# Expert stage: the routing weight and the linear half's limits move off GpSimd

## The chip, the cores and the metric

One Trainium2 chip, eight cores. Each core runs the same program on its own eighth of the batch, and no core waits for another. The time of a run is that of the slowest core, in microseconds (us). Before the change three runs took 619.15, 619.33 and 619.72 us, median 619.33.

## What is computed

The input is `x` of shape (64, 375, 192). Three stages follow each other:

- Pooling. Neighbouring rows are paired, giving 187 tokens of 192 channels per sequence; a softmax over the two, of `2x`, weighs them.
- Attention with 12 heads of 16 channels, on the layer-normalised tokens, with quantised weights, scores and outputs and an integer softmax whose result is a power of two. Its output is added to the tokens.
- A mixture of 16 experts, the stage that the change is in, on the layer-normalised result:

```
t = h * rsqrt(mean(h*h) + EPS) * scale
g = t @ gate_w.T + gate_b
vals, idx = top_k(g, 4);  w = softmax(vals)/4          # full_w: w at the four chosen experts, else 0
x_glu, x_lin = split(t @ w1 + b1)                      # for every expert, 192 + 192 columns
x_glu = min(x_glu, 7);  x_lin = clip(x_lin, -7, 7)
y = (x_glu * sigmoid(1.702 * x_glu) * (x_lin + 1)) @ w2 + b2
out = h + 4 * sum over experts of full_w * y
```

Every expert is computed for every token; the routing weight `full_w` is zero for the twelve that were not chosen.

## The kernel before, in words

A core has 8 sequences, taken two at a time: four **blocks**. A block's 374 tokens stand in 384 columns. Work is written as a software pipeline of **bodies** `k` = -1 to 6 with 24 **steps** `t` each, and every engine walks through all bodies and steps in this order, executing its own instructions strictly in the order written. Engines meet only through semaphores (`Signal`; `x.at(b, i)` is the value that stands for item `i` of block `b`). In body `k` run:

- stage A (pooling, layer norm, projections to q, k, v) of block `k+1`;
- the attention of block `k`, in three groups of four heads. A group takes 8 steps for its front (scores, maximum, shift, quotient) and 8 for its back (sum, reciprocal, power of two, transposition, product with v);
- stage C of block `k-1`: output projection (step 13, `pr0`, `pr1`), residual and layer norm (`c_residual`, step 14), split for the 16-bit products (`c_split`, step 15), transposition (`tT0`, step 16), gate, top four and weights (steps 17 to 20);
- the experts of block `k-2`, started three steps early (`FFN_EARLY`).

The experts are 24 **tiles** of 128 hidden rows by 384 token columns, one per step. `ffn_at(k, t)` says which. For tile `f`:

- TensorE (PE) makes the gate half into `B_G` and the linear half into `B_L` by five products each (line 600).
- ScalarE (ACT) writes the gelu of the gate half to `u` (line 706) and `Relu(x + lift)` of the linear half to `lin` (line 779); `lin` has `LRING` = 3 buffers.
- VectorE (DVE), two steps later (`TILE_LAG`), limits `lin` from above and shifts it (a tensor_scalar, which is recorded at the helper's line 996), then makes `min(u, GLU_MAX) * lin` (line 1265).
- GpSimd (POOL), at the same step, multiplies `u` by the routing weight `wb` (line 863). `wb` holds the weight of the tile's expert on each row, for every token. SyncE (SP) brings it by two DMAs per tile (line 455) from `w_rows` in DRAM, where it stored the 16x384 weights of the block (line 441), after ScalarE had written them to `wTs` (line 772). Six buffers (`WRING`); a load waits until the tile six before it is done (`d_act`).
- PE, four steps later (`Y_LAG`), multiplies `u` by `w2` and adds to `B_Y0`, `B_Y1` (line 627).
- At the end of a block DVE adds these to the residual (`block_out`, lines 1273 and 1274) and SP stores it.

On PE a step is: gate products, the small jobs of stages A and C (`misc_jobs`, they share the bank `B_W`), linear products, the `w2` products, the scores (lines 641, 644), the product with v (658, 659), the transposition of the powers (673 to 684). On ACT a step is: gelu, the small jobs, `Relu` of the linear half, the shift of the scores (line 787, steps 1 and 3 of a group), the scaling of a third of `ee` (line 795, step 2), the square (line 801, step 7), the copies of scores (lines 815, 818), of transposed powers (line 823) and of the product with v (line 829). POOL also scales eight of twelve parts of `ee` (line 895), and DVE's `softmax_power` waits for these. POOL computes the two reciprocal roots of stage C (lines 928 to 937) and the residual for the experts (line 944), which waits for the store of the block two before (`stored`).

DVE's order inside a step is: expert tile, `block_out`, stage A, rounding of q and k, `values`, `attention_out`, stage C, softmax parts, routing weights.

Of the kernel before, what the change touches and what calls it, by code (L numbers as in the profile page):

```python
# [28 lines left out]
COLS = 384  # L29
# [37 lines left out]
def build(nc, a):  # L67
# [3 lines left out]
    with ctx:  # L71
# [46 lines left out]
        lift = sb("lift", [128, 1], f32)  # L118
        patlow = sb("patlow", [128, 1], f32)
# [110 lines left out]
        stored = Signal("stored")  # L230
# [64 lines left out]
        d_lin = Signal("d_lin", TILES)  # L295
# [12 lines left out]
        def runs(b):  # L308
            return 0 <= b < BLOCKS
# [69 lines left out]
        def _(sp):  # L379
# [16 lines left out]
            def store(b):  # L396
                sp.wait_ge(*d_out.at(b))
                for i in range(2):
                    sp.dma_start(a["out"][b * 2 + i, 0:128, :], res[b % 2][:, i, :]).then_inc(stored.sem, 16)
                    sp.dma_start(a["out"][b * 2 + i, 128:TOK, :], res[b % 2][REST_ROWS[i][0]:REST_ROWS[i][1], 2, :]  # L400
                                 ).then_inc(stored.sem, 16)
# [73 lines left out]
            sp.wait_ge(stored.sem, 64 * BLOCKS)  # L475
# [217 lines left out]
        def _(sc):  # L693
            S = nc.scalar

            def body(k, par):
                for t in range(STEPS):
# [10 lines left out]
                    for name, b, _, _ in misc_jobs(k, t):  # L708
# [54 lines left out]
                        elif name == "tT1":  # L763
                            sc.wait_ge(*c_tT_ps.at(b, 1))
                            cp = (par + 1) % 2
                            S.copy(tT[cp][:, 2, :].bitcast(f32), B_W[:, 0:192]).then_inc(c_tT.sem, 1)
                            S.copy(tT[cp][0:64, 3, :].bitcast(f32), B_W[0:64, 0:192]).then_inc(c_tT.sem, 1)
                        elif name == "wT":
                            sc.wait_ge(*c_wT_ps.at(b))
                            cp = (par + 1) % 2  # L770
                            S.copy(wT32[cp][:], B_W[0:EXPERTS, 0:COLS]).then_inc(c_wT.sem, 1)
                            S.activation(wTs[cp][:], B_W[0:EXPERTS, 0:COLS], ACT.Copy, scale=1.0 / WSCALE
                                         ).then_inc(c_wT.sem, 1)
                    if runs(d):


                        sc.wait_ge(*d_l_ps.at(d, f))
                        sc.wait_ge(*d_p.at(d, f - LRING))
                        S.activation(lin[f % LRING][:], B_L[:, 0:COLS], ACT.Relu, bias=lift[:]).then_inc(d_v.sem, 1)  # L779

# [65 lines left out]
        def _(pool):  # L846
# [12 lines left out]
            def tile(b, t):  # L859
                slot = (TILES * b + t) % WRING  # L860
                pool.wait_ge(w_copied[slot].sem, 32 * ((TILES * b + t) // WRING + 1))
                pool.wait_ge(*d_p.at(b, t))
                G.tensor_tensor(u[t % RING][:], u[t % RING][:], wb[slot][:], ALU.mult).then_inc(d_act.sem, 1)  # L863


# [22 lines left out]
            def body(k, par):  # L888
                for t in range(STEPS):
# [7 lines left out]
                    d, f = ffn_at(k, t - TILE_LAG)  # L897
                    if runs(d):
                        tile(d, f)
# [38 lines left out]
                    if t == 15 and runs(k - 1):  # L938
# [3 lines left out]
                        if k - 1 >= 2:  # L942
                            pool.wait_ge(stored.sem, (k - 2) * 64)
# [17 lines left out]
        def _(ve):  # L961
# [14 lines left out]
            V.memset(patlow[:], -PAT_LOW)  # L976
            step(V.memset(lift[:], (LIMIT - 1.0) * WSCALE))
# [281 lines left out]
            def tile(b, t):  # L1259

                ve.wait_ge(*d_v.at(b, t))
                ts(lin[t % LRING][:], lin[t % LRING][:], 2.0 * LIMIT * WSCALE, (1.0 - LIMIT) * WSCALE, ALU.min, ALU.add
                   ).then_inc(d_lin.sem, 1)
                ve.wait_ge(*d_lin.at(b, t))
                V.scalar_tensor_tensor(u[t % RING][:], u[t % RING][:], GLU_MAX, lin[t % LRING][:], ALU.min, ALU.mult  # L1265
                                       ).then_inc(d_p.sem, 1)

# [146 lines left out]
```

## Time and profile before

| | |
|---|---|
| Median of three runs | 619.33 us (619.15 to 619.72) |
| The profiled execution | 619.55 us |
| Its span (core 7, the slowest) | 617.7 us |
| Spans of the eight cores | 612.3 to 617.7 us |
| Mean granted clock of TensorE | 0.974 of full speed on core 7 |
| Medians of the two dies | 614.9 and 614.9 us |

The profile records one execution on the slowest core. "Busy" is the time in which an engine had an instruction running; line numbers are those of the kernel before. In the rows an arrow `<-` between tensors is "out from in", and one after a bracketed time says who ended the idle time. Buffer numbers are left out: `uring` is `u`, `lring` holds `lin` and half of `wb`, `wring` the other half.

### The profile page before, as it was taken

The numbers are of one execution on the slowest core, as the hardware profiler recorded it, in microseconds if no ns is written. First come the engines' busy times: TensorE is split into PE (matmuls) and PEld (weight loads), VectorE is DVE, ScalarE is ACT, GpSimd is POOL, SyncE is SP. The second block draws the span as 40 slices with busy tenths as digits, with TensorE's granted clock in tenths as the row PEclk, the third lists the DMA queues.
The fourth block names the chain that finished last, engine by engine and source line by source line (L and its number), as shares of the span: only waits on it lengthen the run. The fifth ranks groups of instructions, "written<-read, shape, count | busy, mean of one in ns | idle before, by whom it ended". The sixth has DMA issues, their size and how long they took to land.

```text
span 617.7 us, 8176 instructions; the slowest of 8 cores (612.3 to 617.7 us)
## 1 busy us (share of the span) xinstructions
PE 456.2 (74%) x2688; PEld 289.8 (47%) x2688; DVE 469.0 (76%) x744; ACT 336.9 (55%) x668; POOL 288.0 (47%) x285
## 2 busy tenths in 40 slices
PE   0437434549555549999849899984999996999994
PEld 0212211224222215665536566652766774777773
DVE  4433699696999989999998999999898937543331
ACT  0126475937592778767637677763646442434440
POOL 2050284842275373755345336684635723343331
PEclk9999999999999999999979999997999999899998
DMA  4520261110012002111100222111022221034210
GB/s 105 117 70 3 74 220 52 51 52 1 1 51 83 6 24 81 49 43 26 65 23 4 66 71 61 43 41 37 14 67 71 81 61 39 13 83 131 78 38 20
DMA packets 24422, 34.24 MB, mean 55 GB/s; under 512 B 5498, under 2 KB 21818, under 8 KB 24250
## 3 DMA queue, kind: packets, MB, share of 16 engines
q1 hardware_dynamic: 24380, 33.72, 19.3%
q8 instruction: 22, 0.36, 0.2%
q14 instruction: 20, 0.16, 0.1%
HBM read 32.42 MB, written 1.28 MB: 55 GB/s over the span
## 4 chain that ended last, share of the span: by engine, by line
DVE 41%; PE 33%; issue 8%; ACT 6%; POOL 6%; DMA 2%; SPq 2%; DVEq 0%; POOLq 0%; ACTq 0%
PE bank L600 14%; PE bank L627 9%; DVE q L996 6%; DVE q L1159 5%; POOL ee L895 3%; DVE ee L1140 2%; DVE rsum L1142 2%; DVE xq L996 2%; DVE uring L1265 2%; DVE xq L1132 2%; DVE th L996 2%; SPq L382 2%; DVE pf L995 1%; DVE rmax L1115 1%; PE bank L545 1%
## 5 line engine op out<-in xcount | busy, mean ns | idle before, releaser
L627 PE MATMUL bank<-w,uring 128*128 128x192 f32 x576 | 111.7, 332 | 3.1 <-POOL uring L863 3.1
L627 PEld LDWEIGHTS bank<-w,uring 128*128 128x128 f32 x576 | 98.3, 194 | 10.6 <-POOL uring L863 3.8
L863 POOL TENSOR_TENSOR uring<-uring,lring 128x384 f32<-128x384 f32 x48 | 59.9, 1251 | 89.8 <-DVE uring L1265 85.0
L600 PE MATMUL bank<-tT,w1h 128*128 128x384 f16 x384 | 96.5, 334 | 1.8 <-ACT ai L818 1.2
L863 POOL TENSOR_TENSOR uring<-uring,wring 128x384 f32<-128x384 f32 x48 | 66.4, 1388 | 66.2 <-DVE uring L1265 61.6
L600 PE MATMUL bank<-tT,w1l 128*128 128x384 f16 x384 | 95.8, 332 | 0.0
L706 ACT ACTIVATE uring<-bank 128x384 f32<-128x384 f32 x96 | 47.0, 489 | 55.9 <-PE bank L600 55.8
L996 DVE TENSOR_SCALAR lring<-lring 128x384 f32<-128x384 f32 x96 | 34.6, 361 | 51.1 <-ACT lring L779 51.1
L779 ACT ACTIVATE lring<-bank,lift 128x384 f32<-128x384 f32 x96 | 55.9, 582 | 29.8 <-PE bank L600 28.0
L895 POOL TENSOR_SCALAR ee<-ee,rs 128x187 f32<-128x187 f32 x96 | 51.2, 550 | 36.5 <-DVE rs L1146 36.5
L1265 DVE SCALAR_TENSOR_TENSOR uring<-uring,lring 128x384 f32<-128x384 f32 x96 | 64.0, 666 | 3.3
L600 PE MATMUL bank<-tT,w1hR 128*128 128x384 f16 x192 | 63.8, 332 | 0.0
L823 ACT ACTIVATE pt<-bank,patlow 128x576 int16<-128x576 int16 x48 | 35.3, 736 | 41.9 <-PE bank L684 41.8
L787 ACT ACTIVATE ai<-ai,nmax 128x187 f16<-128x187 f16 x144 | 51.6, 443 | 1.7 <-DVE nmax L996 1.7
L600 PEld LDWEIGHTS bank<-tT,w1l 128*128 128x128 f16 x384 | 38.2, 99 | 26.1 <-issue 2.0
L801 ACT ACTIVATE ee<-xq,consts 128x2244 f32<-128x2244 f16 x12 | 26.0, 2166 | 38.6 <-DVE xq L1132 38.6
L600 PEld LDWEIGHTS bank<-tT,w1h 128*128 128x128 f16 x384 | 32.6, 99 | 20.3 <-issue 5.2
L533 PE MATMUL bank<-id,split 128*128 128x128 f16 x24 | 5.3, 288 | 49.1 <-DVE split L1213 29.8
L658 PE MATMUL bank<-pt,vt 128*32 128x192 bf16 x96 | 24.1, 286 | 21.1 <-ACT pt L823 21.1
L1159 DVE SCALAR_TENSOR_TENSOR q<-q,ee 128x2244 bf16<-128x2244 bf16 x12 | 37.0, 3083 | 0.4
L815 ACT ACTIVATE ai<-bank,hmagic,consts 128x374 f16<-128x374 f32 x48 | 31.5, 656 | 4.0 <-PE bank L641 3.8
L1140 DVE SCALAR_TENSOR_TENSOR ee<-ee,consts,q 128x2244 f32<-128x2244 f32 x12 | 31.2, 2599 | 0.0
(191 smaller groups left out, 901.0 us busy)
## 6 DMA issues: line engine op xcount, KB each, us to landing
lring<-w_rows SPq DMA_DIRECT2D x96, 96.0 KB, 2.9
wring<-w_rows SPq DMA_DIRECT2D x96, 96.0 KB, 2.8
lring<-in_w SPq DMA_DIRECT2D x4, 768.0 KB, 4.9
uring<-in_w SPq DMA_DIRECT2D x4, 768.0 KB, 4.9
w<-in_w SPq DMA_DIRECT2D x1, 2304.0 KB, 14.0
x<-in_x SPq DMA_DIRECT2D x8, 192.0 KB
ee<-in_wqk SPq DMA_DIRECT2D x1, 960.0 KB, 8.6
out<-res SPq DMA_DIRECT2D x8, 96.0 KB
```

Source lines behind the costliest of these rows:

```text
L600: last = mm(ps[:, 0:COLS], w[:, col:col + 128], T[:, j, :], start=n == 0, stop=n == 4)
L627: last = mm(o, slot_cols(u[t3 % RING][:, :], s), w2[:, t3, :], start=False, stop=t3 == TILES - 1, skip_group_check=True)
L706: S.activation(u[f % RING][:], B_G[:, 0:COLS], ACT.Gelu_apprx_sigmoid, scale=1.0 / WSCALE).then_inc(d_u.sem, 1)
L779: S.activation(lin[f % LRING][:], B_L[:, 0:COLS], ACT.Relu, bias=lift[:]).then_inc(d_v.sem, 1)
L787: last = S.activation(sc16[:, i, :], sc16[:, i, :], ACT.Relu, bias=nmax[:, i:i + 1])
L823: S.activation(pt[i % 2][:].bitcast(i16), B_PT[:, 0:288].bitcast(i16), ACT.Relu, bias=patlow[:]).then_inc(v_pt.sem, 1)
L863: G.tensor_tensor(u[t % RING][:], u[t % RING][:], wb[slot][:], ALU.mult).then_inc(d_act.sem, 1)
L895: last = G.tensor_scalar(ee[:, i, :], ee[:, i, :], rs4[:, i:i + 1], 1.0, ALU.mult, ALU.mult)
L996: return V.tensor_scalar(out, in0, sc1, sc2, op0, op1)
L1140: V.scalar_tensor_tensor(ee[:], ee[:], cc(CP), q1[:].bitcast(bf16), ALU.add, ALU.mult).then_inc(sem, 1)
L1159: V.scalar_tensor_tensor(q1[:].bitcast(bf16), f4.bitcast(bf16), 6.0, ee[:], ALU.subtract, ALU.mult).then_inc(sem, 1)
L1265: V.scalar_tensor_tensor(u[t % RING][:], u[t % RING][:], GLU_MAX, lin[t % LRING][:], ALU.min, ALU.mult).then_inc(d_p.sem, 1)
```

## The change

POOL no longer takes part in an expert tile. DVE's first instruction of a tile is now `min(u, GLU_MAX) * wb`, which waits for the DMA that brings `wb`. The linear half is limited by ACT alone: after `v = Relu(x + lift)` comes `c = Relu(roof - v)`, in place, so that `(LIMIT+1)*WSCALE - c` is the limited, shifted half. DVE's second instruction makes `(c - (LIMIT+1)*WSCALE) * u`, which has the wrong sign; `wTs` is therefore written with a negative scale. `lin` is now free for ACT when the second DVE instruction is done (`d_act`), where it was `d_p`. The semaphore of the stores is split in two, one per parity of the block, with the same waits in effect.

```diff
+        roof = sb("roof", [128, 1], f32)
...
-        stored = Signal("stored")
+        stored = [Signal(f"stored{i}") for i in range(2)]
...
-        d_lin = Signal("d_lin", TILES)
+        d_cap = Signal("d_cap", TILES)
...
 # SP
-            sp.wait_ge(stored.sem, 64 * BLOCKS)
+            for i in range(2):
+                sp.wait_ge(stored[i].sem, 64 * (BLOCKS // 2))
...
 # ACT
-                            S.activation(wTs[cp][:], B_W[0:EXPERTS, 0:COLS], ACT.Copy, scale=1.0 / WSCALE
+                            S.activation(wTs[cp][:], B_W[0:EXPERTS, 0:COLS], ACT.Copy, scale=-1.0 / WSCALE
                                          ).then_inc(c_wT.sem, 1)
...
                         sc.wait_ge(*d_l_ps.at(d, f))
-                        sc.wait_ge(*d_p.at(d, f - LRING))
+                        sc.wait_ge(*d_act.at(d, f - LRING))
                         S.activation(lin[f % LRING][:], B_L[:, 0:COLS], ACT.Relu, bias=lift[:]).then_inc(d_v.sem, 1)
+                        sc.wait_ge(*d_v.at(d, f))
+                        S.activation(lin[f % LRING][:], lin[f % LRING][:], ACT.Relu, scale=-1.0, bias=roof[:]
+                                     ).then_inc(d_cap.sem, 1)
...
 # POOL
-            def tile(b, t):
-                slot = (TILES * b + t) % WRING
-                pool.wait_ge(w_copied[slot].sem, 32 * ((TILES * b + t) // WRING + 1))
-                pool.wait_ge(*d_p.at(b, t))
-                G.tensor_tensor(u[t % RING][:], u[t % RING][:], wb[slot][:], ALU.mult).then_inc(d_act.sem, 1)
...
-                    d, f = ffn_at(k, t - TILE_LAG)
-                    if runs(d):
-                        tile(d, f)
...
-                            pool.wait_ge(stored.sem, (k - 2) * 64)
+                            pool.wait_ge(stored[(k - 1) % 2].sem, (k - 1) // 2 * 64)
...
 # DVE
+            V.memset(roof[:], 2.0 * LIMIT * WSCALE)
...
             def tile(b, t):
-                ve.wait_ge(*d_v.at(b, t))
-                ts(lin[t % LRING][:], lin[t % LRING][:], 2.0 * LIMIT * WSCALE, (1.0 - LIMIT) * WSCALE, ALU.min, ALU.add
-                   ).then_inc(d_lin.sem, 1)
-                ve.wait_ge(*d_lin.at(b, t))
-                V.scalar_tensor_tensor(u[t % RING][:], u[t % RING][:], GLU_MAX, lin[t % LRING][:], ALU.min, ALU.mult
+                slot = (TILES * b + t) % WRING
+                ve.wait_ge(w_copied[slot].sem, 32 * ((TILES * b + t) // WRING + 1))
+                ve.wait_ge(*d_u.at(b, t))
+                V.scalar_tensor_tensor(u[t % RING][:], u[t % RING][:], GLU_MAX, wb[slot][:], ALU.min, ALU.mult
                                        ).then_inc(d_p.sem, 1)
+                ve.wait_ge(*d_cap.at(b, t))
+                ve.wait_ge(*d_p.at(b, t))
+                V.scalar_tensor_tensor(u[t % RING][:], lin[t % LRING][:], (LIMIT + 1.0) * WSCALE, u[t % RING][:],
+                                       ALU.subtract, ALU.mult).then_inc(d_act.sem, 1)
```

## Rows read from the trace of the kernel before

**Rows 1.** Windows: busy us of PE, PEld, DVE, ACT, POOL with instruction counts; PEclk, DMA share, GB/s.

```profile
356.00:392.00 36.00, 35.81 (x234) 24.23 (x232) 34.05 (x42) 28.05 (x56) 20.37 (x18) 1.00 0.24 64
555.00:604.00 49.00, 49.00 (x304) 36.71 (x303) 16.93 (x37) 19.80 (x37) 18.98 (x19) 1.00 0.27 80
```

**Rows 2.** Waits of PE from 227 to 605 us: total us, times, longest.

```profile
PE bank L533 <- DVE split L1213: 21.2, 3, 8.7
PE bank L627 <- POOL uring L863: 3.1, 2, 1.6
```

**Rows 3.** PE timeline where stage C holds it up: start, us, instruction, idle before.

```profile
320.18 0.27 PE L533 MATMUL bank<-id,split 128*128 128x128 f16 x1 [7.77 <-DVE split L1213]
...
431.00 0.27 PE L533 MATMUL bank<-id,split 128*128 128x128 f16 x1 [8.68 <-DVE split L1213]
...
524.17 0.26 PE L533 MATMUL bank<-id,split 128*128 128x128 f16 x1 [4.78 <-DVE split L1213]
```

**Rows 4.** ACT timeline: copies of the output projection for stage C.

```profile
300.45 0.32 ACT L752 COPY pf<-bank 128x192 f32<-128x192 f32 x1 [0.51 <-PE bank L560]
...
411.10 0.32 ACT L752 COPY pf<-bank 128x192 f32<-128x192 f32 x1 [0.51 <-PE bank L560]
```

**Rows 5.** DVE timeline: starts of stage C, and chain instructions in it.

```profile
305.23 0.74 DVE L1181 TENSOR_TENSOR pf<-pf,prow 128x576 f32<-128x576 f32 x1
...
415.36 0.74 DVE L1181 TENSOR_TENSOR pf<-pf,prow 128x576 f32<-128x576 f32 x1
416.13 1.44 DVE L1183 TENSOR_TENSOR pf<-pf,prow 128x576 f32<-128x576 f32 x1
...
512.04 0.76 DVE L1181 TENSOR_TENSOR pf<-pf,prow 128x576 f32<-128x576 f32 x1 [2.13 <-ACT pf L752]
```

**Rows 6.** Source views: duration ns min/median/max of the tile's instructions.

```profile
L1265 DVE SCALAR_TENSOR_TENSOR uring<-uring,lring x96: 557/559/1259, 236.8 to 605.1; 128x384 f32<-128x384 f32 x96
L996 DVE TENSOR_SCALAR lring<-lring x96: 295/353/793, 236.4 to 604.7; 128x384 f32<-128x384 f32 x96
L863 POOL TENSOR_TENSOR uring<-uring,lring x48: 991/997/3248, 237.5 to 598.0; 128x384 f32<-128x384 f32 x48
L779 ACT ACTIVATE lring<-bank,lift x96: 571/582/611, 230.3 to 604.1; 128x384 f32<-128x384 f32 x96
```

**Rows 7.** DVE timeline: instructions with and without a GpSimd tile beside them.

```profile
298.36 2.50 DVE L1159 SCALAR_TENSOR_TENSOR q<-q,ee 128x2244 bf16<-128x2244 bf16 x1
...
341.84 3.17 DVE L1159 SCALAR_TENSOR_TENSOR q<-q,ee 128x2244 bf16<-128x2244 bf16 x1
...
354.88 1.25 DVE L1265 SCALAR_TENSOR_TENSOR uring<-uring,lring 128x384 f32<-128x384 f32 x1
...
414.18 1.25 DVE L1265 SCALAR_TENSOR_TENSOR uring<-uring,lring 128x384 f32<-128x384 f32 x1
```

**Rows 8.** POOL timeline: a tile, and the scaling of `ee` with tiles behind it.

```profile
354.71 1.00 POOL L863 TENSOR_TENSOR uring<-uring,lring 128x384 f32<-128x384 f32 x1 [3.75 <-DVE uring L1265]
...
367.44 4.93 POOL L895 TENSOR_SCALAR ee<-ee,rs 128x187 f32<-128x187 f32 x8 [5.56 <-DVE rs L1146]
```

**Rows 9.** ACT timeline: relu of a tile and the six shifts behind it.

```profile
372.29 0.59 ACT L779 ACTIVATE lring<-bank,lift 128x384 f32<-128x384 f32 x1
372.75 2.16 ACT L787 ACTIVATE ai<-ai,nmax 128x187 f16<-128x187 f16 x6
```

**Rows 10.** PE timeline: the score product that waits for ACT's copy of that step.

```profile
376.18 0.27 PE L644 MATMUL bank<-kT,qT 16*64 16x187 f16 x2 [0.16 <-ACT ai L815]
```

**Rows 11.** Last step, ACT and PE timelines.

```profile
604.12 0.58 ACT L779 ACTIVATE lring<-bank,lift 128x384 f32<-128x384 f32 x1 [0.32 <-PE bank L600]
...
603.92 5.04 PE L627 MATMUL bank<-w,uring 128*128 128x192 f32 x30
```

**Rows 12.** POOL timeline: its longest wait for a weight's DMA.

```profile
547.39 1.00 POOL L863 TENSOR_TENSOR uring<-uring,lring 128x384 f32<-128x384 f32 x1 [4.29 <-DMA lring<-w_rows]
```

**Rows 13.** The page's first part: busy us, share of the span, instructions.

```profile
PE 456.2 (74%) x2688; PEld 289.8 (47%) x2688; DVE 469.0 (76%) x744; ACT 336.9 (55%) x668; POOL 288.0 (47%) x285
```

More of the change, by code:

```diff
@@ L398, in store @@
                 for i in range(2):
-                    sp.dma_start(a["out"][b * 2 + i, 0:128, :], res[b % 2][:, i, :]).then_inc(stored.sem, 16)
+                    sp.dma_start(a["out"][b * 2 + i, 0:128, :], res[b % 2][:, i, :]).then_inc(stored[b % 2].sem, 16)
                     sp.dma_start(a["out"][b * 2 + i, 128:TOK, :], res[b % 2][REST_ROWS[i][0]:REST_ROWS[i][1], 2, :]
-                                 ).then_inc(stored.sem, 16)
+                                 ).then_inc(stored[b % 2].sem, 16)
             def load_chunk(c):
```

## The prediction, made before the kernel ran

> **What bounds the kernel now.** I read the windows first: in a stretch of full pipeline PE is busy 35.8 of 36.0 us and DVE 34.1, ACT only 28.1; in the last stretch, where the fourth block's experts run alone, PE is busy 49.0 of 49.0 us and DVE 16.9 [rows 1]. So there are two regimes, and in neither does a faster DVE help by itself: while PE has work, it works. What a change can win before 555 us is time in which PE stands still. PE's waits say where that is [rows 2]: 21.2 us in three waits for DVE's `split` of stage C, and 3.1 us in two waits for POOL's multiplication of an expert tile. The three are 7.77, 8.68 and 4.78 us long [rows 3], in the pipelines of the first, the second and the third expert block. Everything before 227 us (no expert tile yet) does not contain the change, except a memset of one column.
>
> Why are the first two of these waits longer than the third? ACT delivers the output projection at 300.45 + 0.32 = 300.77 and at 411.10 + 0.32 = 411.42 [rows 4], but DVE begins stage C at 305.23 and 415.36 [rows 5]: DVE is late by 4.46 and 3.94 us, as it still has older work in its queue. At the third it is DVE that waits (2.13 us, for ACT's `pf`) and it starts at once [rows 5]. So the first two waits hold a part that is DVE's backlog, and the third is the plain length of the chain residual, layer norm, roots on POOL, split.
>
> **DVE per tile.** Before: tensor_scalar 0.353 and scalar_tensor_tensor 0.559 us, medians [rows 6]. After: two scalar_tensor_tensors of the same shape and type, 1.118 us. I take the difference, +0.21 us per tile. Bounds: 0 (the removed one at 0.559, were it lengthened so often) and +0.37 (one release of 0.16 us, as long as the one that PE shows at 376.18 [rows 10], for the added waits on the DMA and on `d_cap`).
>
> **What DVE gets back.** POOL's tile and DVE lengthen each other. L1265 takes 0.559 us at the median and 1.25 at 354.88, where POOL started a tile at 354.71 [rows 6 to 8]; L1159 takes 2.50 us at 298.36 and 3.17 at 341.84 [rows 7]; POOL's tile takes 0.997 us at the median and up to 3.248 [rows 6]. Between 341.84 (the first) and 414.18 (the last, again 1.25 us) [rows 7] I count 16 DVE instructions that are longer than the shortest of their form and have a POOL tile beside them, 15 of them by 0.62 to 0.81 us and one by 0.30, 10.7 us together; two with POOL's value instructions beside them (lines 913, 915) are left out, as these stay. In that stretch DVE handles 20 tiles. So per tile it gains 0.53 and pays 0.21: 0.32 net.
>
> The Trainium skill ("SBUF — State Buffer", Who interferes with whom) says that a DVE instruction with two SBUF inputs and a GpSimd one that reads SBUF exclude each other, the later one blocking fully until the first finishes. The hits agree that it is a block and not a sharing: 0.7 us each, whatever the DVE instruction's own length, 0.56 or 2.50 us [rows 6, 7]. Nothing in the sum hangs on it; it gives rival 1 a part.
>
> **Sum for the pipelines of the first two expert blocks.** First: DVE must come earlier by 4.46 us of backlog, and by as much as PE itself comes earlier. PE's wait for POOL at the `w2` products (about half of 3.1, 1.5 us [rows 2]) goes, since DVE's product is there one POOL tile (1.0 us) plus POOL's queue earlier. So 6.0 us could be had; 16 tiles at 0.32 give 5.1, and that is the limit. Inside the chain one lengthened instruction goes (0.7) and the one tile between `c_residual` and `c_split` grows by 0.21: 0.5. Together 5.6. Second: 3.94 + 1.5 = 5.4 could be had, 20 tiles give 6.4, so 5.4 it is; inside the chain two lengthened instructions go, one of them the 1.44 at 416.13 against 0.74 of its like [rows 5], less 0.21: 1.2. Together 6.6. PE's waits for `split` become 7.77 + 1.5 - 5.6 = 3.7 us and 8.68 + 1.5 - 6.6 = 3.6 us, as PE arrives 1.5 us earlier.
> Third: no backlog, POOL's residual instruction (line 944) still falls beside the chain, the tile in it is covered by the wait for the first root. 0, and DVE can be late by 0.2 at most.
> Gain of PE's standing time: 12.2 us.
>
> **What ACT pays.** The second Relu is not shown by the trace. Nearest rows: 0.582 us for Relu of 128x384 from PSUM with one bias column [rows 6]; 187 columns from SBUF with a bias take 0.36 us each in a row (2.16 for six) [rows 9]. It also waits for the first to end, which otherwise the next instruction overlaps: start to start is 372.75 - 372.29 = 0.46 of 0.59 [rows 9]. So per tile 0.13 (lost overlap) + 0.02 (own wait) + about 0.52 (0.58 less the overlap with what follows): 0.67 us. Bounds: 0.50 (source in SBUF as cheap as half of the row, no penalty) and 1.0 (0.59 whole, plus a wait of 0.3).
> "ScalarE: Activation LUTs" of the Trainium skill (The ACTIVATE instruction and Rules for kernel authors) puts a pointer-bias ACTIVATE at 280 ns + 0.833 per column, 0.60 us here by estimate, and advises VectorE, not ScalarE, for relu and min. The row of L779 (0.582 us) agrees with the price, and for the limit alone the advice holds too, 0.35 us on DVE [rows 6]; followed here, with only the tile's multiplication moved, DVE would carry about 0.35 us more per tile, and nearly all of its net gain would be gone.
>
> Where does it show? In a 36 us stretch with 9 tiles ACT has 36.0 - 28.05 = 7.95 us idle [rows 1], 0.88 per tile, more than 0.67. Idle time is not evenly laid, though. PE meets ACT again one step later, at the scores. There is one place in a group of 8 steps where ACT runs without a pause, from the scaling (step 2) to the second shift (step 3): at 376.18 PE already waits 0.16 us for ACT [rows 10]. Two second Relus lie in front: 1.3 us less what was idle ahead, 1.2 us. In the other five groups with tiles ACT comes to this place after a pause on PE, or waits there itself for DVE; I take 0.3 each, a quarter of the first. Sum 2.7 us, with bounds of 0 (all in idle time) and 8 (two Relus at each of the six groups).
>
> **What costs nothing.** In the last stretch 37 ACT instructions, two a tile, take 19.8 us of PE's 49.0 [rows 1]: 1.07 of 2.65 us a tile, 1.74 with the second Relu; DVE has 1.1. PE's full step hides both; without that cover ACT would show 24 x 0.67 = 16 us. At the very end the last Relu ends at 604.70, with the second and DVE's second product the tile is ready at 605.9, and PE's 30 last products begin at 603.92 and reach it after four fifths of 5.04 us, at about 607.9 [rows 11]. DVE now stands in front of the wait for the weight's DMA, where POOL stood: its longest was 4.29 us, at the fourth block's start [rows 12], when DVE has nothing behind the tile but further tiles, whose products PE takes four steps later. In the middle a weight's load waits for the tile six before, which is ready earlier than now; PE, SP and the stage A work of DVE do not wait. POOL loses 96 tiles of 0.997 us or more [rows 6]; its roots and its scaling of `ee` find it free as before. The split of `stored` and `roof` add no wait.
>
> **Sum.** 12.2 - 2.7 = 9.5 us. From the profiled 619.55 us that is 610.0; that execution is 0.22 above the median, so I keep 610.0 against 619.33.
>
> **Rivals.**
> 1. *DVE stays late* (0.22). DVE is not always the last: before `softmax_power` it waits for POOL's eight scalings, which took 4.93 us at 367.44 [rows 8], and with less to do it arrives earlier and waits longer. Then DVE comes earlier by a third only: (5.1 + 5.4) / 3 = 3.5, and 1.7 in the two chains, less half of ACT's 2.7, which is partly hidden behind the late DVE: 3.9 us, 615.6. For it: the scaling is on the chain already. Against: three tiles and more lie between, and there DVE is busy. The port rule named above makes it a little worse: both new instructions have two SBUF inputs and would exclude the scaling where they meet; three tiles beside it, by estimate under 1 us a group.
> 2. *ACT in front of PE* (0.08), the other side. If the ring PE, ACT, PE has no slack, each second Relu between 227 and 431 us delays PE by its 0.67 us: 48 tiles, 32 us, less the 12.2: 639. It decides from 12.2 / 0.67 = 18 of the 48 on; at half of them the time is 623. For it: ACT is the only engine that gets 64 us more, and the wait at 376.18 shows a place without slack [rows 10]. Against: 0.88 us idle per tile [rows 1].
> 3. *The long DVE instructions are not POOL's doing* (0.05). Then DVE only pays 0.21 us for 48 tiles, 10 us, all in front of the waits for stage C, with ACT's share hidden behind: 629. Against: the coincidence in [rows 7, 8].
> 4. *It cancels* (0.05): rival 1 with an ACT cost of 7 to 8 us, within 0.2% of 619.3.
>
> **Chances and range.** Forecast 0.60, with 605 to 614 as its own range (ACT 0 to 5 us; DVE's tile at 0 to +0.37, where the far end takes 36 x 0.16 = 5.8 us of the gain, of which the 1.0 us that the second block's tiles have to spare bear a part). Faster by over 0.2% (what a measurement of this kernel can tell from no change): 0.60 + 0.22 = 0.82; within: 0.05; slower: 0.08 + 0.05 = 0.13. The range 604 to 620 takes in rivals 1 and 4 and leaves out the two slower ones and a tail below.
>
> **What would show it.** Right: the three waits of PE for `split` at about 3.7, 3.6 and 4.8 us; no DVE instruction of 1.25 us at a tile; DVE starting the first two stage C's within 0.5 us of ACT's `pf`; a second Relu of about 0.58 us, ACT's busy time up from 336.9 [rows 13] to about 390 us; the last 49 us as before. PE's waits for ACT, now few, would grow to about 3 us; at 10 or more rival 2 is at work. If DVE's waits for POOL's scaling grow beyond 2 us a group and the stage C waits stay above 6, it is rival 1. Wrong at the root would be a DVE busy time that grows: from 469.0 [rows 13] + 96 x 0.21 - 48 x 0.53 I expect 464 us or less.

## The result, and the profile after

The changed kernel took 613.51 us at the median (613.0 to 614.04), the kernel before 619.53 us in the same session: ratio 0.9896, 95% interval 0.9873 to 0.992. That is 6.0 us between the medians; 9.5 had been forecast. The profiled execution's slowest core is now core 0 with a span of 611.1 us. First, the page's busy times (part 1, as in [rows 13]):

```profile
PE 458.1 (75%) x2688; PEld 291.5 (48%) x2688; DVE 450.1 (74%) x745; ACT 391.2 (64%) x764; POOL 164.0 (27%) x189
```

POOL has lost 124 us. DVE has one instruction more in all (the memset) and yet 19 us less of busy time, though its tiles cost 10.9 us more (98.6 before, 109.5 after): the rest of its instructions got shorter. ACT has 54 us more. Next, the tile's instructions by source (ns, min/median/max), to be held against [rows 6]:

```profile
L1263 DVE SCALAR_TENSOR_TENSOR uring<-lring,uring x96: 557/559/1573, 237.5 to 599.0; 128x384 f32<-128x384 f32 x96
L1259 DVE SCALAR_TENSOR_TENSOR uring<-uring,lring x48: 494/552/1768, 236.9 to 589.7; 128x384 f32<-128x384 f32 x48
L783 ACT ACTIVATE lring<-lring,roof x96: 614/615/619, 231.3 to 598.4; 128x384 f32<-128x384 f32 x96
```

Both DVE instructions have the forecast duration at the median; the maxima of 1.57 and 1.77 us stand beside POOL's value instructions (lines 908 and 910), which the change leaves where they are. The second Relu takes 0.615 us. Now PE's waits from 225 to 605 us (total, times, longest), which answer to [rows 2]:

```profile
PE bank L535 <- DVE split L1209: 13.3, 3, 5.3
...
PE bank L646 <- ACT ai L820: 3.2, 4, 1.2
PE bank L580 <- ACT qf L742: 3.1, 1, 3.1
```

The same two kinds of wait for ACT (the score copies `ai`, and the `qf` copy ahead of the routing weights) in the kernel before:

```profile
PE bank L578 <- ACT qf L740: 1.6, 1, 1.6
...
PE bank L641 <- ACT ai L818: 0.5, 1, 0.5
PE bank L644 <- ACT ai L815: 0.3, 2, 0.2
```

The waits for DVE's split fell from 21.2 to 13.3 us, those for POOL's tile (3.1 us) are gone, and these two waits for ACT grew from 2.4 to 6.3 us. One by one, on PE's timeline (start, us, instruction, idle before), with [rows 3] and [rows 10]:

```profile
316.35 0.27 PE L535 MATMUL bank<-id,split 128*128 128x128 f16 x1 [5.30 <-DVE split L1209]
339.59 0.62 PE L580 MATMUL bank<-id,gw 128*16 128x128 f32 x3 [3.08 <-ACT qf L742]
376.68 0.27 PE L646 MATMUL bank<-kT,qT 16*64 16x187 f16 x2 [1.11 <-ACT ai L820]
425.99 0.26 PE L535 MATMUL bank<-id,split 128*128 128x128 f16 x1 [3.79 <-DVE split L1209]
518.01 0.26 PE L535 MATMUL bank<-id,split 128*128 128x128 f16 x1 [4.25 <-DVE split L1209]
```

The wait at 339.59 stood at 341.71 in the kernel before, and was 1.64 us:

```profile
341.71 0.49 PE L578 MATMUL bank<-id,gw 128*16 128x128 f32 x3 [1.64 <-ACT qf L740]
```

These landmarks of PE divide the span into sections (slowest core before, slowest core after):

| Section | before | after | |
|---|---|---|---|
| first tile (226.87, after 227.34) to first split | 93.3 | 89.0 | 4.3 won |
| to the routing weights | 21.5 | 23.2 | 1.7 lost |
| to the second split | 89.3 | 86.4 | 2.9 won |
| to the third split | 93.2 | 92.0 | 1.2 won |
| the rest | 93.5 | 93.1 | 0.4 won |

The two sections that end in the first and the second split win, as forecast; the third wins 1.2 us where 0 was forecast; and the short section behind the first stage C gives a part back.

ACT's timeline there shows what:

```profile
326.04 0.58 ACT L781 ACTIVATE lring<-bank,lift 128x384 f32<-128x384 f32 x1 [0.60 <-PE bank L602]
326.65 0.61 ACT L783 ACTIVATE lring<-lring,roof 128x384 f32<-128x384 f32 x1
327.17 2.14 ACT L792 ACTIVATE ai<-ai,nmax 128x187 f16<-128x187 f16 x6
...
330.76 0.57 ACT L781 ACTIVATE lring<-bank,lift 128x384 f32<-128x384 f32 x1
331.36 0.62 ACT L783 ACTIVATE lring<-lring,roof 128x384 f32<-128x384 f32 x1
331.88 1.46 ACT L800 ACTIVATE ee<-ee,rs 128x187 f32<-128x187 f32 x4
...
334.20 0.23 ACT L702 ACTIVATE gt<-gd 128x48 f32<-128x48 f32 x1
...
334.70 0.57 ACT L781 ACTIVATE lring<-bank,lift 128x384 f32<-128x384 f32 x1
335.30 0.61 ACT L783 ACTIVATE lring<-lring,roof 128x384 f32<-128x384 f32 x1
335.82 2.14 ACT L792 ACTIVATE ai<-ai,nmax 128x187 f16<-128x187 f16 x6
...
338.78 0.66 ACT L742 ACTIVATE qf<-bank,qbias,qscale 128x384 f32<-128x384 f32 x1
```

From 326.04 to 339.44 no line has an idle time after the first: shift, scaling and shift of a group follow each other, and three second Relus stand among them. Start to start, first Relu to shift, is 327.17 - 326.04 = 1.13 us; it was 0.46 [rows 9], so 0.67 us per tile. From the start of the first of these Relus to the end of `qf` it is 13.40 us; in the kernel before, 329.60 to 341.56, it was 11.96, with one pause of 0.32 us in it. DVE waits for the tanh of 334.20, and PE for the `qf` that ends at 339.44.

### The profile page after: what moved, and what is told of

It is laid out like the page before. It is cut to its first block, busy times and chain, and to the rows that moved or that the text cites. A ratio compares the mean times of both kernels' runs of the same rounds, so it can differ in the third digit from the quotient of the medians.

```text
span 611.1 us, 8274 instructions; the slowest of 8 cores (605.3 to 611.1 us)
## 1 busy us (share of the span) xinstructions
PE 458.1 (75%) x2688; PEld 291.5 (48%) x2688; DVE 450.1 (74%) x745; ACT 391.2 (64%) x764; POOL 164.0 (27%) x189
## 4 chain that ended last, share of the span: by engine, by line
PE 44%; DVE 26%; ACT 13%; issue 8%; POOL 4%; DMA 2%; SPq 1%; DVEq 0%; ACTq 0%; POOLq 0%
PE bank L602 19%; PE bank L629 11%; DVE q L992 4%; ACT ai L792 3%; DVE q L1155 2%; PE bank L547 2%; SPq L383 1%; DVE xq L992 1%; PE bank L677 1%; ACT ai L820 1%; DVE pf L991 1%; DMA recip<-rec 1%; PE bank L675 1%; DVE rsum L1138 1%; DVE ee L1136 1%
## 5 line engine op out<-in xcount | busy, mean ns | idle before, releaser
L629 PEld LDWEIGHTS bank<-w,uring 128*128 128x128 f32 x576 | 99.6, 196 | 7.0 <-issue 1.6
L893 POOL TENSOR_SCALAR ee<-ee,rs 128x187 f32<-128x187 f32 x96 | 52.7, 566 | 147.2 <-DVE rs L1142 147.2
L1263 DVE SCALAR_TENSOR_TENSOR uring<-lring,uring 128x384 f32<-128x384 f32 x96 | 55.1, 574 | 32.1 <-ACT lring L783 24.6
L783 ACT ACTIVATE lring<-lring,roof 128x384 f32<-128x384 f32 x96 | 59.0, 615 | 3.1
L1259 DVE SCALAR_TENSOR_TENSOR uring<-uring,lring 128x384 f32<-128x384 f32 x48 | 28.1, 585 | 13.7 <-ACT uring L708 8.3
L1259 DVE SCALAR_TENSOR_TENSOR uring<-uring,wring 128x384 f32<-128x384 f32 x48 | 26.3, 548 | 15.9 <-ACT uring L708 9.5
L1155 DVE SCALAR_TENSOR_TENSOR q<-q,ee 128x2244 bf16<-128x2244 bf16 x12 | 32.9, 2744 | 0.4
## 6 DMA issues: line engine op xcount, KB each, us to landing
w<-in_w SPq DMA_DIRECT2D x1, 2304.0 KB, 13.9
```

Of the source, the lines that this page charges most:

```text
L629: last = mm(o, slot_cols(u[t3 % RING][:, :], s), w2[:, t3, :], start=False, stop=t3 == TILES - 1, skip_group_check=True)
L783: S.activation(lin[f % LRING][:], lin[f % LRING][:], ACT.Relu, scale=-1.0, bias=roof[:]).then_inc(d_cap.sem, 1)
L893: last = G.tensor_scalar(ee[:, i, :], ee[:, i, :], rs4[:, i:i + 1], 1.0, ALU.mult, ALU.mult)
L1155: V.scalar_tensor_tensor(q1[:].bitcast(bf16), f4.bitcast(bf16), 6.0, ee[:], ALU.subtract, ALU.mult).then_inc(sem, 1)
L1263: V.scalar_tensor_tensor(u[t % RING][:], lin[t % LRING][:], (LIMIT + 1.0) * WSCALE, u[t % RING][:], ALU.subtract, ALU.mult).then_inc(d_act ...
```

## The experiments

Each was timed against the kernel before in its own session, where that one took 619.91 to 620.53 us; runs of different sessions are therefore compared by their ratios, given with 95% intervals. The changed kernel's is 0.9896 (0.9873 to 0.992). Two more variants, f2 and g2, and two that change little, e4 and f4, stand in the text.

| Run | multiplied by the weight on | limited on | ratio | median us |
|---|---|---|---|---|
| kernel before | POOL | DVE | 1 | 619.53 |
| changed kernel | DVE | ACT | 0.9896 (0.9873 to 0.992) | 613.51 |
| e3 | DVE | DVE | 0.9862 (0.984 to 0.9884) | 612.25 |
| f1 | POOL | ACT | 0.9878 (0.986 to 0.9896) | 612.92 |
| e1 | DVE | not at all | 0.9775 (0.9758 to 0.9792) | 606.24 |
| e2 | DVE, and a spare one on POOL | ACT | 1.0191 (1.0156 to 1.0226) | 631.48 |
| f3 | DVE | DVE at 25 tiles, ACT at 71 | 0.9786 (0.9768 to 0.9805) | 606.53 |
| g1 | DVE | DVE at 26 other tiles, ACT at 70 | 0.9939 (0.9915 to 0.9964) | 616.33 |

**e1: what does the second Relu cost?**

```diff
-                        sc.wait_ge(*d_v.at(d, f))
-                        S.activation(lin[f % LRING][:], lin[f % LRING][:], ACT.Relu, scale=-1.0, bias=roof[:]
-                                     ).then_inc(d_cap.sem, 1)
...
-                ve.wait_ge(*d_cap.at(b, t))
+                ve.wait_ge(*d_v.at(b, t))
...
-                V.scalar_tensor_tensor(u[t % RING][:], lin[t % LRING][:], (LIMIT + 1.0) * WSCALE, u[t % RING][:],
+                V.scalar_tensor_tensor(u[t % RING][:], lin[t % LRING][:], (LIMIT - 1.0) * WSCALE, u[t % RING][:],
```

> Leaves out the upper limit of the linear half (the second Relu on ACT), everything else as changed. Theory 1 (the change won what POOL's tile cost DVE, and ACT's second Relu gave a part of it back, above all where ACT runs without a pause behind the shifts and scalings): PE's wait for the routing weights falls from 3.1 back to about 1.6 us or less, its waits for ACT's score copies from 3.2 to under 0.5, and the time is 4 to 6 us below the changed kernel's 613.5: 608 to 609.5. Theory 2 (ACT's Relu is hidden everywhere and the missing 3 us of the forecast are DVE's): within 1 us of 613.5.

Measured: 606.24 us, 0.9775. e1 leaves out the limit, and with it the change of sign that the negative `wTs` asks for, so its output is not that of the kernel; nothing waits on a value. The time falls by more than theory 1 asked for: the Relu costs 1.2% (0.9896 - 0.9775), about 7.5 us. The wait for the routing weights is back at its old length, and the waits for score copies are down to one of 0.5 us. PE's timeline, and the window behind that wait (busy us with counts of PE, PEld, DVE, ACT, POOL, then PEclk, DMA share, GB/s), in e1:

```profile
337.76 0.49 PE L580 MATMUL bank<-id,gw 128*16 128x128 f32 x3 [1.64 <-ACT qf L742]
```

```profile
340.00:360.00 20.00, 20.00 (x129) 13.37 (x129) 19.13 (x28) 13.81 (x24) 0.00 (x0) 1.00 0.30 72
```

The same window of the changed kernel, and the next:

```profile
340.00:360.00 20.00, 20.00 (x121) 13.54 (x120) 16.94 (x27) 14.83 (x25) 0.00 (x0) 0.92 0.33 56
360.00:380.00 20.00, 18.88 (x121) 12.93 (x119) 17.24 (x25) 18.75 (x42) 4.68 (x8) 1.00 0.36 90
```

PE is busy for all of the 20 us in both, but gets 121 instructions done against 129: behind the wait of 3.08 us its granted clock is 0.92 of 2.4 GHz on average (0.60 from 340 to 344 us, so mostly the lower level of 1.2 GHz, and 1.00 from 344 on); in e1, behind 1.64 us, it is 1.00 throughout. This is the slowest core, and not every core did it. All eight cores of the changed kernel's execution show the wait of 3.1 us, but behind it the clock fell on four (0, 2, 4 and 5) and stayed at 1.00 on the other four. Core 1 in the same window:

```profile
340.00:360.00 20.00, 20.00 (x130) 13.37 (x129) 18.58 (x28) 16.24 (x27) 0.00 (x0) 1.00 0.29 66
```

Between the first and the second split the four cores with the fall take 109.6 to 109.9 us, the four without 106.7 to 106.8, and before the change all eight took 110.6 to 110.8. So where the clock falls it costs 3.0 us, more than the 1.4 us by which the wait grew; why it falls on one core and not on the next, with the same wait, is open. Behind the waits of 1.64 us (kernel before, e1, e3, f2, f3, g2) no core shows a fall there. And from 360 us ACT is busy 18.75 of 20 us.

What e1 keeps, 1 - 0.9775, is what the change wins without the price on ACT: 13.9 us (12.9 to 15.0 by the interval). This holds two things, POOL out of the tile and the limit off DVE; e3 below parts them.

**e2: is it the collision, or POOL's place in the chain?** POOL does the same amount of work again, on buffers of its own, and nobody waits:

```diff
+                    dd, fd = ffn_at(k, t - TILE_LAG)
+                    if runs(dd):
+                        pool.wait_ge(*d_act.at(dd, fd))
+                        G.tensor_tensor(dum[0][:], dum[0][:], dum[1][:], ALU.mult).then_inc(d_dum.sem, 1)
+                        pool.wait_ge(*d_dum.at(dd, fd))
```

> The changed kernel with one more instruction per expert tile: POOL multiplies two buffers of 128x384 that nobody else uses, right after the tile is done, and no engine waits for it. Theory 1 (DVE and POOL lengthen each other, and this is what the change removes): DVE instructions with about 0.7 us more come back, PE's waits for split grow from 13.3 towards 20 us, and the time rises by 5 to 10 us to 619 to 624. Theory 2 (the gain is POOL's absence from the chain of a tile, not the collision): the time stays within 1 us of 613.5.

Measured: 631.48 us, 1.0191, which is 2.95% or 18 us above the changed kernel and worse than the kernel before. POOL's place in the chain can't do that, so theory 2 is out. Theory 1 had the sign, but the size was nearly twice its upper figure of 10 us. The same instruction of DVE, by form (busy us, mean ns | idle before), and the page's first part, in e2:

```profile
L1272 DVE SCALAR_TENSOR_TENSOR uring<-lring,uring 128x384 f32<-128x384 f32 x96 | 65.2, 679 | 22.5 <-ACT lring L785 14.6 <-DVE uring L1268 0.5
```

```profile
PE 461.7 (73%) x2688; PEld 292.8 (46%) x2688; DVE 493.5 (78%) x747; ACT 392.4 (62%) x764; POOL 292.4 (46%) x285
```

The mean is 679 ns against 574 in the changed kernel; the minimum is 557 in both. DVE's busy time rises by 43 us over 96 spare instructions, 0.45 us each, with only two memsets more to do. PE's first two waits for split:

```profile
324.06 0.26 PE L537 MATMUL bank<-id,split 128*128 128x128 f16 x1 [8.98 <-DVE split L1218]
439.37 0.27 PE L537 MATMUL bank<-id,split 128*128 128x128 f16 x1 [10.59 <-DVE split L1218]
```

There is a rival within e2: the spare instructions also stand in POOL's own queue, ahead of its scaling of `ee` and its roots, and could make DVE wait for these. They hardly do. From 225 to 605 us DVE waits for the scaling as follows in e2, against 3.9 us in the kernel before and 0.8 in the changed one, and 0.8 us for the roots in all three:

```profile
DVE q L1001 <- POOL ee L895: 2.3, 2, 1.2
```

So a POOL instruction that nothing needs costs more than the whole change brings, and it does so by lengthening DVE's instructions; POOL's queue can hold 2 to 3 us of it at most.

**e3: the limit on DVE instead of ACT.**

```diff
-                ve.wait_ge(*d_cap.at(b, t))
+                ve.wait_ge(*d_v.at(b, t))
+                ts(lin[t % LRING][:], lin[t % LRING][:], 2.0 * LIMIT * WSCALE, -1.0, ALU.min, ALU.mult
+                   ).then_inc(d_cap.sem, 1)
+                ve.wait_ge(*d_cap.at(b, t))
...
-                V.scalar_tensor_tensor(u[t % RING][:], lin[t % LRING][:], (LIMIT + 1.0) * WSCALE, u[t % RING][:],
+                V.scalar_tensor_tensor(u[t % RING][:], lin[t % LRING][:], (1.0 - LIMIT) * WSCALE, u[t % RING][:],
```

(ACT's second Relu is taken out as in e1. Only POOL's part of the tile has moved, against the kernel before.)

> POOL is out of the tile as in the change, but the limit of the linear half stays on DVE as a tensor_scalar of 0.35 us, so DVE has three instructions per tile and ACT one Relu. Theory 1: DVE pays 0.35 us x 40 tiles in the two pipelines that it holds back, 14 us less what ACT no longer costs (5): slower than the changed kernel by 5 to 9 us, 618 to 622. Theory 2 (ACT is what the full pipeline hangs on, DVE has slack): 608 to 611, faster than the changed kernel.

Measured: 612.25 us, 0.9862. Neither theory's figure holds. Moving the multiplication alone brings 1.4% or 8.5 us. The limit costs 0.87% or 5.4 us on DVE (against e1), not 10 or more, so three instructions on DVE are no worse than two and a Relu on ACT; whether they are better can't be told, as the two intervals overlap. The first two waits for split are long again:

```profile
319.88 0.26 PE L535 MATMUL bank<-id,split 128*128 128x128 f16 x1 [7.40 <-DVE split L1206]
427.02 0.27 PE L535 MATMUL bank<-id,split 128*128 128x128 f16 x1 [6.98 <-DVE split L1206]
```

but PE's waits for ACT are as short as in e1 (1.65 us for the routing weights). Nearly the same total, paid in another place. That gave the next question: if ACT pays in one stretch and DVE in another, can each tile be limited where it is free?

**e4: the Relu one step later.**

```diff
+                    dl, fl = ffn_at(k, t - 1)
+                    if runs(dl):
+                        sc.wait_ge(*d_v.at(dl, fl))
+                        S.activation(lin[fl % LRING][:], lin[fl % LRING][:], ACT.Relu, scale=-1.0, bias=roof[:]
+                                     ).then_inc(d_cap.sem, 1)
                     if runs(d):
                         sc.wait_ge(*d_l_ps.at(d, f))
```

> The second Relu of a tile is issued one step later, between the small jobs and the first Relu of the next tile, where ACT waits 0.3 to 0.8 us for PE in most steps; all else as changed. Theory 1: in steps with that pause it is free and the wait for the first Relu goes; where ACT has no pause (steps 17 to 20 and the scaling to the second shift) it costs the same. 1 to 2 us below 613.5: 611.5 to 612.5. Rival: it delays nothing that was late before, and the small jobs' copies come earlier, PE's wait for the routing weights does not move: within 0.5 us of 613.5.

Measured: 613.38 us, 0.9887 (0.9871 to 0.9903), as the changed kernel. ACT's busy time falls from 391.2 to 375.1 us, since the Relu overlaps what is before it, and the wait for the routing weights from 3.08 to 2.17. But what ACT gains, DVE loses: the limited half is ready a step later, and DVE stands waiting for it 43 times, 71.1 us in all (24.6 in the changed kernel), 6.9 us of it between the first two stages C, where the changed kernel has 0.2. PE's waits for split grow with it, from 13.3 to 16.1 us:

```profile
PE bank L535 <- DVE split L1211: 16.1, 3, 5.6
```

Neither theory is confirmed in full: the time is the rival's, but the wait it named did move.

**f1: ACT limits, POOL keeps the weight.** The fourth corner of the square. GpSimd's `tile` and its call are put back, and DVE has one instruction:

```diff
-                V.scalar_tensor_tensor(u[t % RING][:], u[t % RING][:], GLU_MAX, wb[slot][:], ALU.min, ALU.mult
-                                       ).then_inc(d_p.sem, 1)
...
-                                       ALU.subtract, ALU.mult).then_inc(d_act.sem, 1)
+                                       ALU.subtract, ALU.mult).then_inc(d_p.sem, 1)
```

> ACT limits the linear half with two Relus as in the change, but POOL keeps the multiplication by the routing weight, so DVE has one instruction per tile (0.56 us); the clamp of the gate half at GLU_MAX is left out. DVE's own work falls by 0.56 us per tile against the changed kernel, POOL's tile comes back. If the collision costs about 0.5 us per tile on DVE and POOL's tile delays PE's products by 3 us as in the kernel before, this is 615 to 619, slower than the changed kernel although DVE has half of its work; if the collision is worth less than one DVE instruction (0.56 us), it is 606 to 612.

Measured: 612.92 us, 0.9878, between the two cases. One DVE instruction per tile with the collision is worth as much as two without. PE's waits in f1:

```profile
PE bank L535 <- DVE split L1219: 12.3, 3, 5.0
...
PE bank L646 <- ACT ai L820: 3.2, 3, 1.4
PE bank L580 <- ACT qf L742: 3.1, 1, 3.1
```

The waits for ACT are those of the changed kernel; those for split are 3.40, 3.9 and 4.98 us where it has 5.30, 3.79 and 4.25. PE's wait for POOL's tile (3.1 us before) has not come back, though POOL has its old place in the chain: it was not POOL's place alone that held PE. Where ACT has the limit, ACT's waits are there, whoever multiplies. So either half of the change alone brings 1.2 to 1.4%, and no more than that can be told for both together. The waits fit this: e3 still pays at split (18.7 us in all) and not at ACT, f1 and the changed kernel pay less at split (12.3 and 13.3) and more at ACT.

**f2, f3, g1, g2: where the limit costs nothing.** In the bodies with attention a tile is limited on DVE (as in e3) if its step is in a list, on ACT otherwise (the signal `d_cap` becomes one per buffer of `lin`, as two engines now give it):

```diff
+def on_dve(b, f):
+    k, t = divmod(24 * (b + 2) - FFN_EARLY + f, 24)
+    return k <= 3 and t in MIXED
```

f2 takes steps 1, 2, 3 of each group (`t % 8`), 18 tiles.

> The changed kernel, but in the bodies with attention the tiles whose Relu falls into steps 1, 2 and 3 of a group (18 of 48), where ACT has its shifts and scalings, are limited on DVE by a tensor_scalar; the others on ACT. Theory (ACT's second Relu costs where ACT runs without a pause, DVE's limit where DVE is behind, ahead of stage C): PE's waits for ACT's score copies go and the wait for the routing weights is 1.6 to 2.3 us; DVE pays 9 x 0.35 us before stage C where it has little to spare. 609.5 to 612. Rival (the two costs simply add up by the number of tiles on each engine, 7.5 us for 48 on ACT, 5.5 for 48 on DVE): 612.9.

Measured: 607.95 us, 0.9805 (0.9788 to 0.9823), better than both cases; the wait for the routing weights is 1.64 us, the first for split 6.6. f3 takes the steps from 17 to 3 of the next body, 25 tiles.

> As the one before, but the tiles of the 11 steps from 17 to 3 of the next body (behind stage C, where ACT has the tightest stretch and DVE's backlog does not yet matter) are limited on DVE, and those of steps 4 to 16, ahead of stage C, on ACT. Theory: the wait for the routing weights is 1.6 us, TensorE's clock does not fall after it, and the waits for split are near those of the changed kernel, 5.3 and 3.8 us: 608.5 to 611. Rival (costs add up by number): 612.6.

Measured: 606.53 us, 0.9786 (0.9768 to 0.9805). Both theories asked for less of a gain. The limit now costs nothing that can be told: e1, which has none, is at 0.9775 (0.9758 to 0.9792). f3 beats the changed kernel by 1.1%, with intervals that don't touch. PE's timeline in f3:

```profile
316.02 0.27 PE L541 MATMUL bank<-id,split 128*128 128x128 f16 x1 [4.65 <-DVE split L1216]
337.67 0.49 PE L586 MATMUL bank<-id,gw 128*16 128x128 f32 x3 [1.64 <-ACT qf L748]
421.26 0.26 PE L541 MATMUL bank<-id,split 128*128 128x128 f16 x1 [3.78 <-DVE split L1216]
```

g1 is the mirror image, steps 4 to 16, 26 tiles.

> The mirror image of f3: in the bodies with attention the 26 tiles of steps 4 to 16, ahead of stage C, are limited on DVE, the other 25 on ACT. Nearly the same number on each engine as in f3 (25 and 26). Theory 1 (the place decides: ACT has no pause from step 17 to 3, DVE none from step 4 to 16): both costs are paid, PE waits 3.1 us for the routing weights and 6 to 7 us in each of the first two waits for split: 612 to 616. Theory 2 (the number decides, any even split relieves both engines): as f3, 606 to 608.

Measured: 616.33 us, 0.9939 (0.9915 to 0.9964), 9.8 us above f3 with one tile more on DVE. PE's timeline in g1:

```profile
319.80 0.26 PE L541 MATMUL bank<-id,split 128*128 128x128 f16 x1 [7.42 <-DVE split L1216]
342.51 0.80 PE L586 MATMUL bank<-id,gw 128*16 128x128 f32 x3 [3.10 <-ACT qf L748]
429.06 0.27 PE L541 MATMUL bank<-id,split 128*128 128x128 f16 x1 [5.35 <-DVE split L1216]
```

It has the long first split wait of e3 and the long wait for the routing weights of the changed kernel. The place decides, not the number.

g2 is f3 with step 10 on DVE too.

> f3 with the tile of step 10 limited on DVE as well. f3's PE still waits 0.85 and 0.73 us for ACT's score copies at step 12. Theory 1: these two waits go or shrink to 0.2, and DVE pays 0.35 us once before each stage C: within 1 us of f3's 606.5, 605.5 to 607. Rival (DVE has nothing to spare there): the waits for split grow by as much, 606.5 to 607.5.

Measured: 608.60 us, 0.9813 (0.9791 to 0.9836). Neither figure holds. The last waits for score copies shrink (0.85 to 0.56 us, and 0.73 us to none), but the first two waits for split grow from 4.65 and 3.78 to 5.39 and 4.61 us: DVE has nothing to spare two steps ahead of stage C. The intervals of f3 and g2 overlap a little, so the extra 2 us are likely, not certain, and with them the reading of DVE's slack.

**f4: one scaling fewer on ACT** (`SHARE` 3 instead of 4, in the changed kernel).

> The changed kernel with 3 instead of 4 of the twelve scalings of ee on ACT and 9 on POOL, which is now free. ACT has 0.36 us less per group in its tightest stretch, POOL's part of the chain grows by 0.44 us. If ACT's stretch decides: 611.5 to 613. If DVE waits for POOL's part instead: 613.5 to 615.

Measured: 613.18 us, 0.9879 (0.9858 to 0.9899): no difference from the changed kernel that can be told, and between the two cases. It does not decide between them.

## Why the prediction was right, and where it was not

The direction and the cause of the gain held, and most of its place; the size was 6.0 us and not 9.5, within the range but short by a third. The term that failed is ACT's price: 2.7 us in the sum, 7.5 as measured.

- *PE's waits for split hold DVE's backlog.* Right for the second. Forecast 3.7, 3.6 and 4.8 us, measured 5.30, 3.79 and 4.25. At the second stage C DVE starts at 411.41 with `pf` ready at 411.31. At the first it starts at 301.78 with `pf` ready at 299.41, still 2.4 us late where 4.46 were and "within 0.5 us" had been forecast. The sum had itself said that 5.1 of 6.0 us could be had there; DVE came 3.9 us earlier, counted from the first tile. At the third, where the sum has 0, the wait is 0.53 us shorter: the prediction looked at POOL's residual instruction there, but a POOL tile at 519.67 stood beside the chain too, and without it one instruction of the chain is 0.74 us shorter (before, after):

```profile
519.80 2.57 DVE L995 TENSOR_SCALAR pf<-th,crstd 128x192 f32<-128x192 f32 x3 [0.81 <-POOL crstd L937]
...
514.38 1.83 DVE L991 TENSOR_SCALAR pf<-th,crstd 128x192 f32<-128x192 f32 x3 [0.81 <-POOL crstd L932]
```

- *DVE's tile costs 0.21 us more and gets 0.53 back.* Right in kind: no form of the tile is longer at the median, and DVE's busy time is 450.1 us where "464 or less" was said. e2 shows the collision as the cause by putting it back, and DVE's waits for POOL in it leave at most 2 to 3 us to POOL's queue.
- *The sum on this side, 12.2 us.* e1 has everything but the Relu and gains 13.9 us (12.9 to 15.0): a little more than forecast. As the first wait for split shrank less than forecast (5.30 against 3.7), this agreement is in part luck: the 1.2 us at the third section, for one, were not in the sum.
- *ACT's price per tile, 0.67 us.* Right: 0.67 in the rows at 326.04 to 327.17, 0.615 of it the instruction. ACT is busy 391.2 us, "about 390" had been said. "ScalarE: Activation LUTs" of the Trainium skill (What ACT_TABLE_LOAD costs) gives about 280 ns + 0.833 ns per column for an ACTIVATE with a pointer bias, by estimate 0.60 us here; the trace has 0.615 for the source in SBUF.
- *Where ACT's price shows, 2.7 us.* This is the term that was mis-sized: 7.5 us, near its upper bound of 8 and for another reason than the one given there. The prediction said "there is one place in a group of 8 steps where ACT runs without a pause" and gave the other groups 0.3 us each. It had judged by PE's waits at the scores. It left out the stretch from step 17 to 20 of the body, where two shifts and the scaling follow each other with hardly a pause, and the tanh ahead of the routing weights and the `qf` copy come late in it. PE's 1.64 us at 341.71 was already there before, released by ACT: it marked a place without slack, and three second Relus (2.0 us) lie ahead of it. It grew by 1.4 us, and on the four cores whose clock fell behind it another 3.0 us went. The waits for score copies grew by 2.4 us (0.8 to 3.2). The sign "PE's waits for ACT would grow to about 3 us" missed too: these two kinds alone are 6.3. What of the 7.5 us is left beyond these was not located.
- *What costs nothing.* Right: the last stretch is as long as before, DVE's waits for the weight's DMA (5.3 and 6.4 us) are not passed on: no wait of PE for a tile's product is in its list.
- *Rivals.* Rival 1 named POOL's scaling as what would hold DVE; its waits for it did not grow but fell (3.9 us before, one of 0.8 after, from 225 to 605 us), and no stage C wait stayed above the 6 us that it asked for. Rival 2's mechanism is real with 11 tiles' worth of exposure (7.5 / 0.67) where 18 would have turned the sign. Rival 3 is refuted by e2. Rival 4 had the size of ACT's cost (7 to 8 us) right, but tied it to rival 1, which did not come.
- *The advice of the Trainium skill to use VectorE for relu and min ("ScalarE: Activation LUTs", Rules for kernel authors).* The prediction said that, followed here, nearly all of DVE's net gain would be gone. In time e3 says no: 0.9862, no worse than the change. In the waits for split a good part is gone (7.40 and 6.98 us where the change has 5.30 and 3.79, and the kernel before 7.77 and 8.68), but ACT's price is saved. f3 limits on DVE only behind stage C and has neither cost.

Not fully settled: why e2 costs 18 us and not 10. Its DVE has two instructions per tile that can be hit: 40 of its 192 are longer than their median by more than 0.15 us, against 18 of 192 in the kernel before. So the hits did become more frequent with the second instruction; f1, with one per tile, is on that side too: by estimate, its DVE's busy time of 422.2 us holds 27 us of collision (the changed kernel's 450.1 less its 54.4 us of first products is 395.7), against 43 in e2. Against the kernel before, e2 is 11.8 us slower, near the 10 us that rival 3 had worked out for a DVE that pays and gets nothing back. How the hits fall step by step was not tried.

## What to carry to other kernels

An engine's load is to be weighed stretch by stretch: here the same limit cost 7.5 us when it always went to ACT, 5.4 when it always went to DVE, and nothing that could be told when each tile went to the engine with a pause at that step. A wait of PE that is already there, as the 1.64 us here, can mark a place without slack: count what the change puts in front of it. And a GpSimd instruction here cost what it did to VectorE's instructions beside it; where VectorE sets the end, as in this kernel ahead of stage C, even unneeded work on GpSimd is dear.

## What the runs showed of the hardware that was not expected

A spare POOL multiplication of 128x384, which took 1.0 us, cost DVE 0.45 us of busy time on average and the kernel 18 us in 96 of them. A Relu from SBUF took 0.615 us, one of the same size from PSUM 0.580. The granted clock of TensorE stayed at 1.00 on all eight cores in the 20 us behind a wait of 1.64 us (e1); at the same place of the program, behind a wait of 3.1 us, it fell on four of eight cores (0.92 on average over 20 us on core 0) and stayed at 1.00 on the others, and the fall cost 3.0 us.
